# An attention and ternary-FFN kernel: first batch reordered, two tiles of the later batches with a second butterfly, one FFN placed later

## The diff under test

At the start, VectorE fills a piece of the (still unused) ternary weights with ones and TensorE does 9 dummy matmuls with it. Batch 0: a sixth item gets a bank of its own (the FFN's) and is done ahead of the first attention; items 10 and 11 come later, FFN 0 to 3 are placed two by two in the attention of tiles 6 and 7, and the lists of ScalarE, VectorE, GpSimd and the DMA queue follow. GpSimd computes the weight thresholds of all four chunks at once, and one operation of each norm is merged into another. Batches 1 to 3: tiles 0 and 1 do two Hadamard stages on VectorE, with a negated half of z that ScalarE writes, so that the matmuls are 128 columns wide; FFN 0 comes behind the whole attention of tile 4. A product order inside the items is also exchanged.

```diff
-EARLY = 5
+EARLY = 6
+WAKE = 9
+BLOCK_ROWS = (0, 2, 1, 3)
+TWICE = (0, 1)
-FIRST_FREE = {5: 1, 6: 2, 7: 3}
+FIRST_FREE = {6: 2, 7: 3, 8: 1}
+def twice(b, i):
+    return b > 0 and i in TWICE
-        first_banks = [*ps_item, *ps_had]
+        first_banks = [*ps_item, *ps_had, ps_ffn]
 # TensorE, item
-                steps = [... ((kt_hi, kt_hi), (kt_hi, kt_lo), (kt_lo, kt_hi)) for c in range(NC)]
+                steps = [... ((kt_hi, kt_hi), (kt_lo, kt_hi), (kt_hi, kt_lo)) for c in range(NC)]
+            def wake():
+                pe.wait_ge(wake_set, 1)
+                for _ in range(WAKE):
+                    nc.tensor.matmul(ps_ffn[:], w_tern[:, 0, 0:P], w_tern[:, 0, :], start=True, stop=True)
 # TensorE, hadamard
+                if twice(b, i):
+                    for c, row in enumerate(BLOCK_ROWS):
+                        for part in range(2):
+                            last = nc.tensor.matmul(had_bank(b, i)[:, P * row:P * row + P], ut[:, i % 2, NC * part + c, :],
+                                                    had_h[:, 0, 0:P], start=(part == 0), stop=(part == 1))
+                    last.then_inc(had_done, 1)
+                    return
 # TensorE, batch
-                item(b, 10)
-                attention(b, 3, 0, 12)
                 if first:
+                    attention(b, 3, 0, 12)
+                    item(b, 10)
                     weight_row()
-                hadamard(b, 1)
-                item(b, 11)
+                    hadamard(b, 1)
+                    attention(b, 4, 0, 15)
+                    item(b, 11)
+                else:
+                    item(b, 10)
+                    attention(b, 3, 0, 12)
+                    hadamard(b, 1)
+                    item(b, 11)
                 if first:
-                    attention(b, 4, 0, 15)
                     attention(b, 5, 0, 6)
                     hadamard(b, 2)
-                    attention(b, 5, 6, 12)
+                    attention(b, 5, 6, 18)
+                    hadamard(b, 3)
                     pe.wait_ge(w_row_done, 1)
-                    for k in range(2):
-                        pe.wait_ge(wt_in[k], 16)
-                    ffn(b, 0)
-                    attention(b, 5, 12, 18)
-                    ffn(b, 1)
-                    hadamard(b, 3)
                 for i in range(6 if first else 4, NT - 1 if last else NT):
-                    attention(b, i, 0, 2 * i)
-                    if not held(b, i - 4):
-                        ffn(b, i - 4)
-                    attention(b, i, 2 * i, 3 * i + 3)
+                    if first:
+                        attention(b, i, 0, 2 * i - 8)
+                        if i == 6:
+                            for k in range(2):
+                                pe.wait_ge(wt_in[k], 16)
+                        ffn(b, 2 * i - 12)
+                        attention(b, i, 2 * i - 8, 2 * i + 3)
+                        ffn(b, 2 * i - 11)
+                        attention(b, i, 2 * i + 3, 3 * i + 3)
+                    else:
+                        middle = 3 * i + 3 if i == 4 else 2 * i
+                        attention(b, i, 0, middle)
+                        if not held(b, i - 4):
+                            ffn(b, i - 4)
+                        attention(b, i, middle, 3 * i + 3)
                     hadamard(b, i - 2)
+            wake()
             first_items()
             item(0, 3)
             item(0, 4)
+            item(0, 5)
 # ScalarE, keep_z
+                if twice(b, i):
+                    nc.scalar.activation(z_neg, ps_att[i % 2][:, HD:D], ACT.Identity, bias=mv[:, i, 0:1],
+                                         scale=-1.0).then_inc(z_neg_done, 1)
 # VectorE, butterfly
+                if twice(b, i):
+                    even = ps[:, HD:D].rearrange("p (s q) -> p s q", s=2)
+                    ...
+                    nc.vector.scalar_tensor_tensor(out=even, in0=ps[:, 0:P].unsqueeze(1).broadcast_to([P, 2, P]), scalar=mean,
+                                                   in1=z_pair(b, i, 0), op0=ALU.subtract, op1=ALU.add).then_inc(u_half_done, 1)
+                    nc.vector.scalar_tensor_tensor(out=u_odd[:], in0=ps[:, P:HD].unsqueeze(1).broadcast_to([P, 2, P]), scalar=mean,
+                                                   in1=z_pair(b, i, 1), op0=ALU.subtract, op1=ALU.add).then_inc(u_half_done, 1)
+                    dve.wait_ge(u_half_done, 2 * done + 2)
+                    nc.vector.tensor_tensor(ps[:, 0:HD].rearrange("p (s q) -> p s q", s=2), even, u_odd[:],
+                                            ALU.add).then_inc(u_done, 1)
+                    nc.vector.tensor_tensor(even, even, u_odd[:], ALU.subtract).then_inc(u_done, 1)
+                    return
 # VectorE, batch 0
                 for i in range(4, NT - 1 if last else NT):
-                    butterfly(b, i)
+                    if first and i == 5:
+                        scale_ffn(b, 0)
+                    if not (first and i == 4):
+                        butterfly(b, i)
+            nc.vector.memset(w_tern[:, 0, :], 1.0).then_inc(wake_set, 1)
 # GpSimd, norm and thresholds
-                nc.gpsimd.tensor_tensor(std[:, at], var_eps[:, at], rstd[:, at], ALU.mult).then_inc(std_done, 1)
-                pool.wait_ge(std_done, NT * b + i + 1)
-                nc.gpsimd.tensor_tensor(gain[:, at], std[:, at], one[:], ALU.add).then_inc(gain_done, 1)
+                nc.gpsimd.tensor_scalar(gain[:, at], var_eps[:, at], rstd[:, at], 1.0, ALU.mult, ALU.add).then_inc(gain_done, 1)
+            def thresholds():
+                pool.wait_ge(w_abs_done, NC)
+                nc.gpsimd.tensor_scalar(w_scale[:], w_abs[:], 1.0 / D, QMIN, ALU.mult, ALU.max).then_inc(w_scale_done, 1)
+                ...
             def below(k):
-                nc.gpsimd.tensor_scalar(w_scale[:, at], w_abs[:, at], 1.0 / D, QMIN, ALU.mult, ALU.max).then_inc(w_scale_done, 1)
                 ...
```

More of the change, by code:

```diff
@@ L27 @@
 UNIT = LIFT * D**0.5
-POOL_CONSTS = 7
+POOL_CONSTS = 6
 ITEMS = [(0, 0, HALF), (1, P, HALF), (2, 2 * P, HALF), (0, HALF, L), (3, 3 * P, HALF + P),
@@ L66, in item_of_tile, with twice_before @@
     return next(k for k, (key, first, end) in enumerate(ITEMS) if key == j and first <= P * i < end)
+def twice(b, i):
+    return b > 0 and i in TWICE
+def twice_before(b, i):
+    return sum(twice(*divmod(n, NT)) for n in range(NT * b + i))
 def by_tensor(b, i):
@@ L108, in build @@
         minus_half = sb("minus_half", [P, 1])
-        one = sb("one", [P, 1])
         round_up = sb("round_up", [P, 1])
@@ L133, in build @@
         a_lo = sb("a_lo", [P, item_base(NI)], F32R)
-        z = sb("z", [P, RING, D])
+        z = sb("z", [P, RING * D + HD])
+        u_odd = sb("u_odd", [P, 2, P])
         uh = sb("uh", [P, 2, 2, D], F16)
@@ L150, in build @@
         rstd = sb("rstd", [P, NT])
-        std = sb("std", [P, NT])
         gain = sb("gain", [P, NT])
@@ L182, in build @@
         z_done = sem("z_done")
+        z_neg_done = sem("z_neg_done")
         sq_done = sem("sq_done")
@@ L192, in build @@
         x_lo_done = sem("x_lo_done")
+        u_half_done = sem("u_half_done")
         u_done = sem("u_done")
@@ L200, in build @@
         idents_done = sem("idents_done")
+        wake_set = sem("wake_set")
         wt_in = [sem(f"wt_in{k}") for k in range(2)]
@@ L220, in build @@
         rstd_done = sem("rstd_done")
-        std_done = sem("std_done")
         gain_done = sem("gain_done")
@@ L260, in ffn_bank, with z_slot, z_pair @@
             return ps_att[0] if held(b, i) and i % 2 == 0 else ps_ffn
+        def z_slot(b, i):
+            return z[:, D * ((NT * b + i) % RING):D * ((NT * b + i) % RING) + D]
+        z_neg = z[:, D * RING:D * RING + HD]
+        def z_pair(b, i, quarter):
+            near = D * ((NT * b + i) % RING) + HD + P * quarter
+            far = D * RING + P * quarter
+            at = z[:, near:near + P]
+            return bass.AP(tensor=at.tensor, offset=at.offset, ap=[at.ap[0], [far - near, 2], [1, P]])
         def had_bank(b, i):
@@ L326, in batch @@
                         transpose_q(b, 1)
-                        transpose_q(b, 2)
-                    if s >= (5 if b == 0 else 2) and not (last and s == NT - 2):
+                    if b == 0 and 5 <= s <= 6:
+                        transpose_q(b, s - 3)
+                    if s >= (6 if b == 0 else 2) and not (last and s == NT - 2):
                         transpose_q(b, s - 2)
@@ L338, in batch @@
                         store(b - 1, NT - 2 + s)
-                    if s >= 4 and not held(b, s - 4):
+                    if b == 0 and s >= 6:
+                        store(b, 2 * s - 12)
+                        store(b, 2 * s - 11)
+                    elif b and s >= 4 and not held(b, s - 4):
                         store(b, s - 4)
@@ L377, in item @@
                 pe.wait_ge(kt_lo_done[0], NC * b + NC)
-                if end > HALF:
+                by_chunk = at_start and k == 3
```

(174 more changed lines are left out.)

## The computation

```python
def reference(x, ctx, weight):                    # (4,1024,512), (4,1024,512), (512,512)
    n = layernorm(x)
    scores = tril(einsum('btd,bsd->bts', ctx, ctx))
    x = x + n + einsum('bts,bsd->btd', scores, n)
    u = layernorm(x) @ H                          # Hadamard 512 x 512, scaled
    uq = round(u / s) * s                         # s = max|u| of the row / 7, clipped to -8..7
    wq = ternary(weight) * mean|weight| of the row
    return x + uq @ wq.T
```

## The kernel as it stood

| | |
|---|---|
| time, median of 3 runs | 283.11 us (280.29 to 283.14) |
| profiled execution | 282.29 us, span 279.7 us |
| PE busy | 265.0 us, 95% |
| DVE, ACT, POOL busy | 204.3, 182.6, 165.5 us |
| PE busy in 0 to 8, 8 to 32 us | 3.12, 24.00 us |
| PE busy in 200 to 260, 260 to 280 us | 59.77, 13.84 us |

### One profiled run, no edit

The page is one execution under the profiler, slowest core; times in us unless marked ns, Lnnn a source line. Parts: engine busy times, 40 slices in busy tenths (PEclk is TensorE's granted clock), DMA queues, the critical chain, the costliest instruction groups (busy, mean ns, idle before and its releaser), DMA issues.

```text
span 279.7 us, 4603 instructions
## 1 busy us (share of the span) xinstructions
PE 265.0 (95%) x1416; PEld 209.7 (75%) x1416; DVE 204.3 (73%) x426; ACT 182.6 (65%) x324; POOL 165.5 (59%) x359
## 2 busy tenths in 40 slices
PE   3999997899999999999999999999999999999983
PEld 2988886577778888667787888767777788778741
DVE  1777679786878767787786867879687776774484
ACT  3568579957646457868745556896645854976560
POOL 0589894496683464297685645277688526441165
PEclk9999999999999999999999999999999999999998
DMA  6990565655763981565751892655757226235434
GB/s 219 365 376 9 157 145 116 111 131 138 140 141 93 254 271 23 132 142 133 159 131 56 261 262 61 103 108 131 170 149 116 67 65 77 56 60 116 93 99 183
DMA packets 66024, 39.30 MB, mean 140 GB/s; under 512 B 52816, under 2 KB 53200, under 8 KB 66000
## 3 DMA queue, kind: packets, MB, share of 16 engines
q1 hardware_dynamic: 65424, 38.35, 56.2%
q10 hardware_dynamic: 576, 0.66, 0.7%
HBM read 18.02 MB, written 8.39 MB: 94 GB/s over the span
## 4 chain that ended last, share of the span: by engine, by line
PE 63%; POOL 10%; DMA 7%; ACT 6%; DVE 6%; issue 5%; SPq 1%; POOLq 0%; ACTq 0%; DVEq 0%
PE ps_att L418 26%; PE ps_item L384 23%; PE ps_had L442 7%; PE ps_ffn L464 7%; DMA qt<-q 3%; POOL w_below L1068 2%; DMA kt_raw<-ctx_dram 2%; DMA ut<-uh 2%; POOL y L1058 2%; ACT v L611 2%; DVE x_lo L804 1%; ACT uh L598 1%; POOL z_rstd L1053 1%; ACT x_hi L578 1%; ACT q L621 1%
## 5 line engine op out<-in xcount | busy, mean ns | idle before, releaser
L418 PE MATMUL ps_att<-x_hi,a_hi 128*128 128x512 f32 x144 | 58.5, 406 | 1.6 <-DVE x_lo L804 1.4
L1050 POOL TENSOR_SCALAR z_var<-z_sq 128x1 f32<-128x1 f32 x32 | 7.3, 228 | 85.9 <-ACT junk L590 85.3
L418 PE MATMUL ps_att<-x_hi,a_lo 128*128 128x512 f32 x144 | 57.7, 401 | 0.0
L418 PE MATMUL ps_att<-x_lo,a_hi 128*128 128x512 f32 x144 | 56.9, 395 | 0.0
L574 ACT ACTIVATE a_hi<-ps_item,rstd 128x512 fp32r<-128x512 f32 (+3 forms) x46 | 26.3, 577 | 39.8 <-DVE ps_item L782 31.3
L1058 POOL TENSOR_TENSOR y<-y,z 128x512 f32<-128x512 f32 x31 | 41.1, 1331 | 2.6 <-DVE y L845 2.6
L384 PE MATMUL ps_item<-kt_hi 128*128 128x512 f32 (+3 forms) x172 | 40.8, 359 | 0.0
L384 PE MATMUL ps_item<-kt_lo,kt_hi 128*128 128x512 f32 (+3 forms) x172 | 37.6, 340 | 0.0
L384 PE MATMUL ps_item<-kt_hi,kt_lo 128*128 128x512 f32 (+3 forms) x172 | 37.5, 340 | 0.0
L598 ACT ACTIVATE uh<-ps_att,z_rstd 128x512 f16<-128x512 f32 x32 | 22.0, 686 | 21.7 <-POOL z_rstd L1053 18.5
L789 DVE SCALAR_TENSOR_TENSOR a_lo<-ps_item,rstd,a_hi 128x512 fp32r<-128x512 f32 (+3 forms) x46 | 27.8, 609 | 9.5 <-ACT a_hi L574 9.1
(11 more groups left out here) (81 smaller groups left out, 482.2 us busy)
## 6 DMA issues: line engine op xcount, KB each, us to landing
kt_raw<-ctx_dram SPq DMA_DIRECT2D x32, 256.0 KB, 5.3
x_raw<-x_dram SPq DMA_DIRECT2D x31, 256.0 KB, 3.2
out_dram<-y SPq DMA_DIRECT2D x31, 256.0 KB, 3.0
w_raw<-weight_dram SPq DMA_DIRECT2D x4, 256.0 KB, 7.5
ut<-uh SPq DMA_TRANSPOSE x31, 4.1
qt<-q SPq DMA_TRANSPOSE x30, 2.5
x_raw<-x_dram ACTq DMA_DIRECT2D x1, 256.0 KB, 3.6
out_dram<-y ACTq DMA_DIRECT2D x1, 256.0 KB, 2.1
```

The costliest lines, as they stand in the source:

```text
L418: last = nc.tensor.matmul(ps_att[i % 2][:], l[:, at:at + P], r[:, j, :], start=(n == 0), stop=(n == 3 * i + 2))
```

## Measured

Change in run time: -0.88%.

The changed kernel takes 279.38 us (median of 16 runs, 277.96 to 280.78), the kernel before 281.62 us (16 runs, 280.29 to 284.08): ratio 0.9912, 95% interval 0.9889 to 0.9935, so 2.2 us gained. The profiled execution of the changed kernel took 280.78 us, the slowest of its runs, with a span of 278.9 us; single traces are therefore compared stage by stage, and times by the medians.

What follows compares the result with a forecast made beforehand. TensorE was taken to bound batches 1 to 3, with batch 0 looser; 1.7 + 1.7 + 2.3 + 0.8 = 6.5 us led from 283.1 to 276.6 us, 8 times in 10 between 272.5 and 281.5.

Steps and rivals of the forecast that it cites:

- the four terms of its sum: Whole kernel: dummy matmuls 1.7, batch 0 idle time 1.7, narrower Hadamard matmuls 2.3, first FFN moved 0.8 us; together 6.5 us.
- The two of batch 0: Batch 0: 1.7 us from dummy matmuls bringing full speed early, 1.7 us from less TensorE idling in 32 to 60 us.
- the other two: Batches 1 to 3: 2.3 us from halved Hadamard columns in six tiles; batches 1 and 2: 0.8 us from moving the first FFN.
- 1.7 of the 2.7 us: Batch 0, 32 to 60 us: fewer GpSimd operations and later, looser work on other engines remove 1.7 us of TensorE idling.
- The head start of the clock: Start of batch 0: dummies bring real matmuls to full speed; at most 3 us, 1.7 kept because of the context wait.
- The narrow Hadamard matmuls: Six tiles in batches 1 to 3: eight matmuls with halved columns take 0.5 instead of 0.89 us, gaining 2.3 us.
- off the path: Same six tiles: two more VectorE and one more ScalarE operation per tile were taken not to delay the bounding TensorE work.
- FFN 0 behind all of tile 4: Batches 1 and 2: the first FFN's later place takes most of TensorE's 0.5 us idle in each, 0.8 us.

## Review

### Why the forecast gain was too large, and what the 2.2 us are

The direction was right, the size was not: 6.5 us were forecast (283.1 to 276.6 us), 2.2 us came (281.62 to 279.38 us). The forecast started from three runs whose median was 1.5 us above that of 16 runs; the rest of the miss is in the four terms of its sum. The two of batch 0 (3.4 us together) brought 2.3 us, and the other two (3.1 us) brought nothing.

- **The main cause of the gain is the new order of batch 0.** With batch 0 alone changed, dummy matmuls included, the kernel takes 278.99 us, ratio 0.9902 (0.9868 to 0.9937), as much as the whole change. Without the dummy matmuls the whole change takes 280.07 us, ratio 0.9951 (0.9923 to 0.9980), so by the medians about half of the gain needs no head start, and the dummies added to the kernel before gain nothing. What the order removes is seen in the trace without the dummies: TensorE's wait of 1.4 us at tile 5, for an operand that VectorE made 5.8 us later in its old list; in 46 to 54 us TensorE is busy 7.35 us instead of 5.45, and batch 1 starts 2.0 us earlier. The forecast took 1.7 of the 2.7 us that TensorE idled in 32 to 60 us; without the dummies 1.6 us of them are gone, so the size was near. Its reason, fewer GpSimd operations, was not shown: GpSimd is busy 7.63 of 8 us in 32 to 40 us, not less than before (7.32), and the merged operations, the exchanged products and the chunkwise wait for the second half of the context were not tried by themselves.
- **The head start of the clock, counted as 1.7 us, is worth nothing alone and, by the medians, about 1 us with the new order.** The dummy matmuls added to the kernel before give 281.54 against 281.25 us, ratio 1.0001 (0.9980 to 1.0021): in the trace TensorE then waits 2.0 us for the second half of the context, and after that wait the granted clock falls to 0.50 (in 16 to 18 us), so that the first attention starts later than without them (19.60 against 18.23 us). The change without the dummies has the ratio 0.9951 (0.9923 to 0.9980), with them 0.9912 (0.9889 to 0.9935); these come from different sets of runs and their intervals meet, so the size of this term is not settled. The step that failed is that a lead of 1.7 us at the first steps stays to the end. In the changed kernel it is 1.5 us at the first attention (19.28 us, 20.81 without the dummies) and 0.1 us at tile 3's attention (35.32 and 35.44), where TensorE waits 1.18 us for an operand that VectorE makes no earlier; in four other traces with the same batch 0, 0.4 to 1.1 us of it is left there.
- **The narrow Hadamard matmuls, counted as 2.3 us, do save that time on TensorE, and it is lost again.** This is the largest part of the miss. Eight take 0.43 to 0.46 us instead of 0.80 to 0.89, about as estimated. The Trainium skill (TensorE: Matmul & The Clock Gate, section Back-to-back issue gap) gives about 81 ns for each 128-column matmul with its weight load in a stream; the trace disagrees with 0.43 / 8 = 54 ns. With these matmuls and nothing added on the other engines the kernel takes 277.13 us, ratio 0.9851 (0.9820 to 0.9882). With the negated half of z that ScalarE writes for the second butterfly it takes 278.79 us, 0.9911 (0.9884 to 0.9939), and the whole change without narrow matmuls and second butterfly 278.73 us, 0.9902 (0.9877 to 0.9926). The step that failed is the half sentence that the extra VectorE and ScalarE operations are "off the path". The negation stands between keeping a tile and squaring it, and so ahead of the square, the scale from GpSimd, the scaled halves, the item copies behind them and at last the quantised tile 1 and its DMA transpose, for which the second FFN of the batch waits. The trace shows the square 0.94 us after z with the negation and 0.72 us without. The Trainium skill (TensorE: Matmul & The Clock Gate, section Architectural detail) says that ScalarE and VectorE work strictly first in, first out; the trace agrees, the square comes behind the negation. In the trace of the changed kernel TensorE waits for transposes 4.4 us, in that of the kernel before 1.2. In batch 2 the wait stands at the second FFN (1.19 us), but in batch 1 at the Hadamard of tile 2 (1.34 us); the 1.33 us at the start of batch 3 can't be put on the second butterfly, since the kernel before with the dummies shows 1.17 us there. Only 0.2 us a batch of the negation's price is followed step by step; the rest is seen as longer waits for transposes, whose landing times differ between traces, and its cause is open.
- **FFN 0 behind all of tile 4, counted as 0.8 us, brings nothing that can be measured.** The idle 0.5 us in batches 1 and 2 stood before the second FFN of the batch (at 119.20 and 184.51 us), not the first, and the work ahead of the second is the same in either order. With FFN 0 in its old place, no second butterfly and the new batch 0 the ratio is 0.9902, with it in the new place 0.9902 too. The step that failed is taking a wait at an FFN for a wait at FFN 0 without looking at which one it was.
- My theory after the result, that the stretch up to the second FFN holds no TensorE step and so can't gain from faster matmuls, fell as well, as far as the medians go: narrow matmuls without the extra operations gain 1.6 us on the run with neither (277.13 and 278.73 us; the intervals of the two meet). There item 10's last matmul had been one step of that stretch, and ScalarE's copy of it moved from 20.33 us after the batch's first attention to 19.96.

### What to carry to other kernels

When one engine is relieved by giving work to another that is 65 to 75% busy, ask where in the other's list the new operation stands: here an operation of 0.47 us ahead of a round trip over three engines cost as much as the narrow matmuls had saved. Before a wait is counted as gain, find the very instruction that waits, and check whether what it waits for is moved too. A faster start of one engine lasts only until it next waits for something that the start doesn't move, so look for the first such wait and change the order there as well.

### What the runs showed of the hardware

Three things were unexpected. Nine dummy matmuls during the wait for the first load bring TensorE to the upper clock level before its first real work; the granted-clock column reads 1.00 in both kernels there, and only the durations (0.63 and 0.40 us for the same matmul) tell them apart. The level can be lost again: with the dummies alone TensorE waited 2.0 us for its next operand, and shortly after it went on, the granted clock was 0.50 in 16 to 18 us. And a DMA transpose of a quantised tile lands in 2.4 us as a rule, but in up to 4.1 to 4.3 us in six of the eight traces; those of the scaled tiles vary from 3.0 to 7.7 us.
